# Reordering the pipelined attention loop: each score half-step wrapped around the row-maxima products, with the turns behind the first block

**Profiler page.** The page is one execution under the profiler, slowest core; times in us unless marked ns, Lnnn a source line. Parts: engine busy times, 40 slices in busy tenths (PEclk is TensorE's granted clock), DMA queues, the critical chain, the costliest instruction groups (busy, mean ns, idle before and its releaser), DMA issues.

```text
span 364.8 us, 5662 instructions
## 1 busy us (share of the span) xinstructions
PE 309.6 (85%) x1874; PEld 208.5 (57%) x1874; DVE 246.8 (68%) x622; ACT 168.6 (46%) x331; POOL 103.2 (28%) x190
## 2 busy tenths in 40 slices
PE   3899889999898869999999999879247679999990
PEld 2657668888686635565565566456133345566540
DVE  4464998886579795786987987953776324454457
ACT  2544463714522136887787787735705012222101
POOL 2422753109560121111111110030137602333413
PEclk9999969999999995999999999968856579999995
DMA  6810000004943059933103100000002232231047
GB/s 175 351 24 2 0 0 4 0 0 179 344 105 82 2 216 410 340 44 81 39 3 75 43 2 2 0 2 1 0 33 105 73 92 62 82 102 53 25 136 239
DMA packets 18922, 32.14 MB, mean 88 GB/s; under 512 B 3886, under 2 KB 14969, under 8 KB 18255
## 3 DMA queue, kind: packets, MB, share of 16 engines
q1 hardware_dynamic: 17278, 27.85, 24.3%
q0 software_dynamic: 1536, 3.68, 2.8%
q10 hardware_dynamic: 80, 0.26, 0.2%
HBM read 18.54 MB, written 9.70 MB: 77 GB/s over the span
## 4 chain that ended last, share of the span: by engine, by line
PE 61%; DVE 24%; issue 5%; ACT 5%; DMA 2%; POOL 2%; SPq 0%; POOLq 0%; ACTq 0%; DVEq 0%
PE psum L1439 8%; PE psum L1222 8%; PE psum L1331 7%; PE psum L1318 7%; DVE mx L836 5%; PE psum L1238 5%; PE psum L1305 4%; PE psum L1281 4%; PE psum L1456 4%; PE psum L1455 3%; PE psum L1153 2%; PE psum L1421 2%; DVE h L776 2%; PE psum L1164 2%; ACT ex L589 1%
## 5 line engine op out<-in xcount | busy, mean ns | idle before, releaser
L836 DVE TENSOR_REDUCE mx<-psum 128x4 f32<-128x1024 f32 x64 | 77.1, 1218 | 21.1 <-PE psum L1305 20.6
L589 ACT ACTIVATE ex<-psum 128x512 f32<-128x512 f32 x128 | 69.6, 597 | 26.8 <-PE psum L1318 26.4
L1318 PE MATMUL psum<-qT,kband 64*128 64x256 f32 x256 | 41.0, 333 | 2.4 <-ACT ex L589 2.4
L1318 PEld LDWEIGHTS psum<-qT,kband 64*128 64x128 f32 x256 | 29.6, 197 | 22.5 <-issue 9.9
L1331 PE MATMUL psum<-ex,vpack 128*32 128x256 f32 x512 | 36.8, 408 | 0.6 <-ACT ex L589 0.6
L1238 PE MATMUL psum<-wd,hs 128*128 128x256 f32 x128 | 33.0, 412 | 4.7 <-DVE hs L804 2.8
L1305 PE MATMUL psum<-kband,qT 64*128 64x512 f32 x128 | 29.7, 464 | 3.9 <-issue 2.3
L1222 PE MATMUL psum<-xnT,wg 128*128 128x256 f32 x128 | 30.7, 383 | 1.8 <-ACT xnT L464 1.8
L1238 PEld LDWEIGHTS psum<-wd,hs 128*128 128x128 f32 x128 | 25.8, 207 | 10.1 <-issue 3.3
L1222 PE MATMUL psum<-xnT,wu 128*128 128x256 f32 x128 | 30.2, 379 | 0.0
L445 POOL DMA_INDIRECT ypair<-yb,outrow x16 | 15.5, 972 | 43.3 <-DVE yb L1052 43.3
(11 more groups left out here) (178 smaller groups left out, 550.9 us busy)
## 6 DMA issues: line engine op xcount, KB each, us to landing
wx<-in_wx SPq DMA_DIRECT2D x1, 8160.0 KB, 24.7
kband<-kT SPq DMA_DIRECT2D x64, 64.0 KB, 2.0
xbuf<-zeros SPq DMA_DIRECT2D x1, 2176.0 KB, 8.3
etok<-xbuf SPq DMA_DIRECT2D x16, 136.0 KB, 2.1
ypair<-zeros SPq DMA_DIRECT2D x1, 2048.0 KB, 12.8
yg<-ypair SPq DMA_DIRECT2D x8, 256.0 KB, 4.1
x<-in_x SPq DMA_DIRECT2D x4, 256.0 KB, 4.5
wg<-in_wg SPq DMA_DIRECT2D x1, 1024.0 KB, 4.8
```

The lines of the kernel that those rows point to most:

```text
L589: nc.scalar.activation(ex[:, k % 2, 2 * u + v, :, :], bank[SCORE_BANKS[u]].rearrange("p (c t) -> p c t", c=CB), ACT.Exp, scale=float(HD) * ...
L836: V.tensor_reduce(mx[:, c, hd:hd + G], psum[:, b0:b0 + 2, :].rearrange("p u (v t) -> p (u v) t", v=2), AX.X, ALU.max).then_inc(s["max_done ...
L1318: mm = M.matmul(bank[SCORE_BANKS[u]][:, S * c:S * c + S], kband[rows, b % 2, kv, v, c * P:c * P + P], qT2[rows, kv, :], start=True, stop=True)
```

**Timings so far.**

- median of 3 runs: 371.65 us (371.5 to 372.06)
- profiled execution: 366.5 us, its span 364.8 us
- PE busy: 309.6 us (85%)
- DVE busy: 246.8 us (68%)
- ACT busy: 168.6 us (46%)
- POOL busy: 103.2 us (28%)

**Computes.**

```python
xn = layernorm(x)                                  # (4, 256, 256): 32 query heads of 8
qh = xn.reshape(B, S, KV=8, G=4, D=8)              # 4 query heads share one key/value head
kh = vh = ctx_512.reshape(B, T=256, KV=8, D=8)
scores  = einsum('bkgsd,bktd->bkgst', qh, kh) / sqrt(8)
weights = softmax(scores, axis=-1)
out     = einsum('bkgst,bktd->bkgsd', weights, vh)
x = x + tanh(g_xattn[1]) * out.reshape(B, S, 256)
```

**Change tried.** On TensorE, `s2` is now one bank at a time. A block is `s2(.., u=0)`, then both `t1` products (now `u` = 1 first), then `s2(.., u=1)`, so that neighbouring products lie on different halves of the rows. The order of a step was t1 half 0, s2 half 0, turn_second, pv, s2 half 1, t1 half 1, turn_back, turn_first. It becomes first block, turn_second or turn_first, pv, turn_back, second block. `turn_back` moves from odd steps to even ones. ScalarE copies the turned first queries behind the first two exponentials instead of behind all four. VectorE copies `turn_back`'s result between the two maxima of the same step, and the parts of the output update take new places between the maxima; one wait is added ahead of the copy.

```diff
--- before.py
+++ after.py
@@ -64,7 +64,7 @@
 
 def turn_back_step(gi):
 
-    return (group_last(gi) + LAG + 2) // 2 * 2 + 1
+    return (group_last(gi) + LAG + 3) // 2 * 2
 
 
 TURN_BACK_AT = {turn_back_step(gi): gi for gi in range(NG * B)}
@@ -584,6 +584,8 @@
                                bank[TURN_BANK].rearrange("p (k t) -> p k t", k=2)).then_inc(s["q2_copied"], 1)
 
             def weight_exp(k, v):
+                if not 0 <= k < STEPS:
+                    return
                 for u in range(2):
                     act.wait_ge(s["s2_mm"], G * k + 2 * v + u + 1)
                     nc.scalar.activation(ex[:, k % 2, 2 * u + v, :, :],
@@ -614,16 +616,14 @@
             def attend(n):
 
                 k = n - LAG
-                if 0 <= k < STEPS:
-                    weight_exp(k, 0)
+                weight_exp(k, 0)
                 if n % 2 == 1 and 0 <= (n - 3) // 2 < PAIRS:
                     q2_copy((n - 3) // 2)
+                if n % 2 == 0 and n // 2 + 1 < PAIRS:
+                    q1_copy(n // 2 + 1)
                 if k - 1 in GROUP_AT:
                     pv_copy(GROUP_AT[k - 1])
-                if 0 <= k < STEPS:
-                    weight_exp(k, 1)
-                if n % 2 == 0 and n // 2 + 1 < PAIRS:
-                    q1_copy(n // 2 + 1)
+                weight_exp(k, 1)
 
             q1_copy(0)
             for n in range(STEPS + LAG + 2):
@@ -848,6 +848,8 @@
             def bt_copy(gi):
                 k0, k1 = GROUPS[gi % NG]
                 dve.wait_ge(s["bt_tr"], gi + 1)
+                if gi >= NG and gi % NG == 0:
+                    dve.wait_ge(s["o_scaled"], CB * gi // NG)
                 V.tensor_copy(outs[:, :, :, k0:k1, :].rearrange("p c g k d -> p (c g) (k d)"),
                               bank[TURN_BANK][:, 0:S].rearrange("p (c w) -> p c w", w=HW)[:, :, 0:VW * (k1 - k0)]
                               ).then_inc(s["bt_copied"], 1)
@@ -876,20 +878,23 @@
 
             def attend(n):
 
-                work = []
-                if n - 1 in TURN_BACK_AT:
-                    work.append(lambda: bt_copy(TURN_BACK_AT[n - 1]))
+                if n < STEPS:
+                    row_max(n, 0)
+                if n in TURN_BACK_AT:
+                    bt_copy(TURN_BACK_AT[n])
                 b, late = divmod(n - LAG - 2 - NKV, NKV)
-                if 0 <= b < B and late < 3:
-                    steps = x3_steps(b)
-                    work += [steps[0:1], steps[1:3], steps[3:5]][late]
-                for half in range(2):
-                    if n < STEPS:
-                        row_max(n, half)
-                    for step in work[:1] if half == 0 else work[1:]:
-                        step()
-                if n % 2 == 1 and n < STEPS:
-                    set_max(n // 2)
+                steps = x3_steps(b) if 0 <= b < B and late < 3 else None
+                if steps and late > 0:
+                    steps[2 * late]()
+                if n < STEPS:
+                    row_max(n, 1)
+                    if n % 2 == 1:
+                        set_max(n // 2)
+                if steps and late == 0:
+                    steps[0]()
+                    steps[1]()
+                elif steps and late == 1:
+                    steps[3]()
 
             def xT3_copy(b):
                 dve.wait_ge(s["xT3_tr"], b + 1)
@@ -1293,6 +1298,8 @@
                 turn_queries(i, "q2_tr")
 
             def t1(n, c):
+                if n >= STEPS:
+                    return
                 q, kv = n // NKV, n % NKV
                 if kv == 0 and c == 0:
                     pe.wait_ge(s[f"band_ld{q % 2}"], 16 * 4 * G * (q // 2 + 1))
@@ -1300,26 +1307,29 @@
                     pe.wait_ge(s["max_done"], 2 * n - 1 + c)
                 if n % 2 == 0 and c == 0:
                     pe.wait_ge(s["q1_copied"], n // 2 + 1)
-                for u in range(2):
+                for u in (1, 0):
                     rows = slice(PAIR_ROWS * u, PAIR_ROWS * u + PAIR_ROWS)
                     mm = M.matmul(bank[MAX_BANKS[c][u]][:], qT1[rows, kv, c * P:c * P + P],
                                   kband[rows, q % 2, kv, :, :].rearrange("p v t -> p (v t)"), start=True, stop=True)
                 mm.then_inc(s["t1_mm"], 1)
 
-            def s2(k, v):
+            def s2(k, v, u):
+                if not 0 <= k < STEPS:
+                    return
                 b, kv = k // NKV, k % NKV
-                if kv % 2 == 0 and v == 0:
+                if kv % 2 == 0 and v == 0 and u == 0:
                     pe.wait_ge(s["q2_copied"], k // 2 + 1)
-                for u in range(2):
-                    if 2 * k + v >= 1:
-                        pe.wait_ge(s["exp_done"], G * k + 2 * v + u - 1)
-                    rows = slice(PAIR_ROWS * u, PAIR_ROWS * u + PAIR_ROWS)
-                    for c in range(CB):
-                        mm = M.matmul(bank[SCORE_BANKS[u]][:, S * c:S * c + S], kband[rows, b % 2, kv, v, c * P:c * P + P],
-                                      qT2[rows, kv, :], start=True, stop=True)
-                    mm.then_inc(s["s2_mm"], 1)
+                if 2 * k + v >= 1:
+                    pe.wait_ge(s["exp_done"], G * k + 2 * v + u - 1)
+                rows = slice(PAIR_ROWS * u, PAIR_ROWS * u + PAIR_ROWS)
+                for c in range(CB):
+                    mm = M.matmul(bank[SCORE_BANKS[u]][:, S * c:S * c + S], kband[rows, b % 2, kv, v, c * P:c * P + P],
+                                  qT2[rows, kv, :], start=True, stop=True)
+                mm.then_inc(s["s2_mm"], 1)
 
             def pv(k):
+                if not 0 <= k < STEPS:
+                    return
                 b, kv = k // NKV, k % NKV
                 pe.wait_ge(s["exp_done"], G * k + G)
                 gi = NG * b + kv // GV
@@ -1342,28 +1352,25 @@
             def attend(n):
 
                 k = n - LAG
-                if n < STEPS:
-                    t1(n, 0)
+                s2(k, 0, 0)
+                t1(n, 0)
+                s2(k, 0, 1)
                 if n < 2:
                     for r in range(2):
                         down_product(B - 1, 1, 4 * n + r)
-                if 0 <= k < STEPS:
-                    s2(k, 0)
                 if n % 2 == 1 and 0 <= (n - 3) // 2 < PAIRS:
                     turn_second((n - 3) // 2)
-                if 0 <= k - 1 < STEPS:
-                    pv(k - 1)
-                if 0 <= k < STEPS:
-                    s2(k, 1)
-                if n < STEPS:
-                    t1(n, 1)
+                if n % 2 == 0 and n // 2 + 1 < PAIRS:
+                    turn_first(n // 2 + 1)
+                pv(k - 1)
+                if n in TURN_BACK_AT:
+                    turn_back(TURN_BACK_AT[n])
+                s2(k, 1, 0)
+                t1(n, 1)
+                s2(k, 1, 1)
                 if n < 2:
                     for r in range(2):
                         down_product(B - 1, 1, 4 * n + 2 + r)
-                if n in TURN_BACK_AT:
-                    turn_back(TURN_BACK_AT[n])
-                if n % 2 == 0 and n // 2 + 1 < PAIRS:
-                    turn_first(n // 2 + 1)
 
             def logits(part):
                 c0, c1 = PARTS[part]
```

**Estimate beforehand.** A loop from TensorE through ScalarE's exponentials was taken to set the pace. 14 pairs x 0.29 = 4.1 us plus 3.6 for about 9 turn_backs, less a little, made about 7 us: 378.5 us, range 373.0 to 382.5.

**Effect.** The edit cost 2.4% of the run time.

| | before | after |
|---|---|---|
| median | 371.57 us (4 runs, 367.27 to 372.06) | 376.66 us (4 runs, 376.10 to 378.79) |
| ratio | | 1.0242 (95% interval 1.0198 to 1.0285) |
| profiled span | 364.8 us | 375.0 us |
| PE busy | 309.6 us (85%) | 312.0 us (83%) |
| DVE busy | 246.8 us (68%) | 248.4 us (66%) |

The change is slower: the interval of the ratio lies above 1. Its size is less certain. The ratio says 2.4%, the medians are 5.1 us apart, which is 1.4%, and the profiled execution of the kernel before (366.5 us) was faster than all four of its timed runs, so the spans differ by more, 10.2 us. Ratios leave out runs that lie over 1.5% above the fastest run of the same kernel.

A forecast was written before the change was run, and what follows sets the result against it.

The forecast's parts named there:

- the loop goes through the exponentials: Score products, exponentials, next half's score products, pv: ScalarE's part sets TensorE's pace; steps 3.11 and 3.68 us before.
- The length of the new step: Each step with a turn behind block one, in front of pv: 2.11 + 0.43 + 1.00 = 3.54 us.
- turn_back's price: turn_back, hidden beside the exponentials before, comes on top: roughly 0.4 us each, about 9 of them, 3.6 us.
- The reading of the old long step: Old 3.68 us step: turn_second adds 0.43 before pv, and turn_first overshoots the exponentials' gap a little.
- The forecast of +0.29 a pair: A pair of steps grows from 6.79 to 7.08 us; over 14 full pairs 4.1 us.
- The way to the other side: Better overlap across row halves, first exponential 0.2 to 0.3 us earlier, pair 6.4 us, 366 us; faster given 0.13.

The follow-up runs named there:

- A second comparison: The changed kernel itself, unaltered, timed once more against the kernel before: 1.0224 of it (1.0116 to 1.0331), median 378.57 us against 368.74.

**Why the change made the kernel slower, and where the prediction was right and where not.**

**The main cause: turns were moved out of a gap and onto the loop that sets the pace.** The second half of a step's score products, its two exponentials, the next first half, a turn, pv (the weights times the values) and the second half again form a loop through TensorE and ScalarE. While the exponentials run, TensorE has spare time, and before the change turn_first and turn_back stood there, where they held up neither pv nor the next second half. The change put both behind the first half, where every instruction on TensorE delays pv or the next second half. Measured from the start of one pv to the next, the step that had no turn on the loop grew from 3.11 to 3.58 us, and each turn_back added another 0.37, to 3.95. Over the 20 steps from the fifth pv to the 25th this is 74.19 us against 67.92, and of those 6.3 us, 10 pairs x 0.36 + 7 turn_backs x 0.37 make 6.2. With only the new places of turns and copies and the old order of products, the 20 steps took 74.08 us; with only the new order of products they took 68.02. So the places are the cause, and the interleaving is none. No run puts turn_first alone back: its part is what is left with turn_back back in the gap, 71.45 us against 67.92, or 0.35 a pair. Nor does a run part the new places of the turns from those of the copies; that the turns cost the time rests on the timeline, where the step is made up of TensorE's work and the exponentials.

**That the loop goes through the exponentials, as forecast, is shown.** With exponentials of half the length the changed kernel's 20 steps fell from 74.19 to 67.00 us, with TensorE's work unchanged. The Trainium skill, page "ScalarE: Activation LUTs", section "What ACT_TABLE_LOAD costs", gives an activation with immediate scale and bias 186 ns plus 0.833 ns an element and lets two in a row overlap by about 93 ns. By that, an estimate, two of 512 take 1.13 us and two of 256 0.71 us; the traces agree to 0.05 us, with 1.09 and 0.66 us.

**The length of the new step was right.** Forecast was 2.11 us from second block to turn, 0.43 for the turn, 1.00 for pv, 3.54 in all. Measured are 2.10, 0.46 and 1.00 to 1.01, 3.57 to 3.58.

**turn_back's price was right.** Forecast was roughly 0.4 us each, about nine times. The changed kernel has nine steps of 3.94 or 3.95 us, and with turn_back put back beside the exponentials every step took 3.56 to 3.58 us and 20 steps 2.74 us less, 0.39 for each of seven.

**The reading of the old long step was wrong.** The prediction said that turn_first overshot the gap a little and so made the step with turn_second 3.68 us. What held it was ScalarE's copy of turn_first's result. It stood behind all four exponentials and ended at 210.64; turn_second, which needs the same bank, started at 210.79, 2.25 us after the second half's products, where the end of the first half alone would allow 2.10. In the kernel before turn_first did make the first half start later, 1.47 and not 1.38 us after the second half, but not end later (2.18 and 2.17 us, by modelled ends). With only the order of the products changed the step stayed at 3.69 us, and with ScalarE's copy cut to half as well it fell to 3.57. The change moves this copy ahead of the last two exponentials and so wins that 0.1 us back in every pair: +0.47 on the step that gained a turn, -0.11 on the other, +0.36 a pair. The forecast of +0.29 a pair was a little small because it had the turn at 0.43.

**The way to the other side did not come.** It was that products on different halves of the rows would overlap much better when they are interleaved and shrink the blocks. The six products of the second half kept TensorE for 0.67 us in the old order (208.54 to 209.21) and for 0.67 us in the new one (209.75 to 210.42, with only the order of products changed), and the first exponential, which was to start 0.2 to 0.3 us earlier, started 0.54 us after them in both. The Trainium skill, page "TensorEngine Tiling (Array Packing)", section "Key Properties", says that tiles operate independently and can load weights and multiply in parallel. This trace agrees: a score product on one half of the rows and a maxima product on the other start at 203.87 and 203.88. But the old order also had neighbours on different halves, at the maxima pair and where the score products change banks, and the total is the same. A second block that were shorter without an earlier exponential would have bought only more waiting, since TensorE already stands idle for 0.54 us until the first exponential ends.

**The rest of the span.** The profiled spans differ by 10.2 us: 1.5 up to the fifth pv, 6.3 in the 20 steps, 0.4 in the three steps behind them and 2.0 from there to the end. What the opening costs was not settled. In both kernels the granted clock fell to its lower level, 1.2 GHz, after 134 us, where TensorE had little to do (busy for 0.36 us of the 2 us from 134 to 136 before, 0.52 in the changed kernel), and it came back at different times. Busy time in stretches of 2 us, with the granted clock after the engines as a share of 2.4 GHz, the kernel before and then the changed one:

```profile
144.00:146.00 2.00, 2.00 (x16) 1.24 (x18) 1.21 (x1) 1.36 (x3) 0.00 (x0) 0.66 1.04 413
```

```profile
144.00:146.00 2.00, 1.89 (x10) 1.60 (x10) 1.93 (x4) 1.55 (x3) 0.00 (x0) 0.50 1.03 409
...
148.00:150.00 2.00, 1.60 (x11) 1.32 (x12) 0.99 (x1) 1.28 (x3) 0.00 (x0) 0.83 1.02 402
```

It is back at 2.4 GHz from within 144 to 146 us on in the kernel before, and from within 148 to 150 in the changed one. In a second profile of the same changed kernel the fifth pv came 3.1 us later than before and not 1.5, so this stretch varies from run to run by as much as it differs. At the end of the attention the last two turn_backs now both stand behind the last pv, where before only one did: from the start of the last pv to the end of VectorE's last copy of a turn_back it is 4.12 us and not 2.35. In the changed kernel:

```profile
263.58 1.94 PE L1341 MATMUL psum<-ex,vpack 128*32 128x256 f32 x16 [0.73 <-ACT ex L591]
265.44 0.69 PE L1349 MATMUL psum<-ident,pvT 128*128 128x128 f32 x2
...
266.70 0.66 PE L1349 MATMUL psum<-ident,pvT 128*128 128x128 f32 x2 [0.57 <-DVE outs L853]
267.39 0.31 DVE L853 COPY outs<-psum 128x144 f32<-128x144 f32 x1 [0.84 <-PE psum L1349]
```

The last pv starts at 263.58 and the last copy ends at 267.70. In the kernel before, the same lines; the second attention there ends with this copy at 257.39, and not at about 246:

```profile
255.04 1.07 PE L1331 MATMUL psum<-ex,vpack 128*32 128x256 f32 x16 [0.55 <-ACT ex L589]
...
256.60 0.44 PE L1339 MATMUL psum<-ident,pvT 128*128 128x128 f32 x2 [0.49 <-ACT pvT L597]
257.08 0.31 DVE L851 COPY outs<-psum 128x144 f32<-128x144 f32 x1 [2.17 <-PE psum L1339]
```

Part of that is also the clock. In the window of the last pv, first the changed kernel and then the kernel before, the granted clock (behind the engines) is 0.50 and 1.00:

```profile
263.58:265.44 1.86, 1.86 (x16) 0.59 (x17) 0.00 (x0) 0.00 (x0) 0.00 (x0) 0.50 0.00 0
```

```profile
255.04:256.10 1.06, 1.06 (x16) 0.41 (x16) 0.00 (x0) 0.00 (x0) 0.00 (x0) 1.00 0.00 0
```

The last pv took TensorE 1.86 us (263.58 to 265.44), where at the higher level one takes 1.00 to the start of what follows. No run separates the two. Behind the last copy the two kernels take the same, 107.4 us before and 107.3 in the changed one, so the 2.0 us lie between the 28th pv and this copy.

**The total.** The forecast was 378.5 us, 6.9 over the median before, in a range of 373.0 to 382.5. The medians are 376.66 and 371.57, 5.1 us apart. The ratio of 1.0242 would be 9.0 us on 371.57; why it lies above the quotient of the medians, 1.014, is not shown here. A second comparison gives 1.0224 (1.0116 to 1.0331). The sign and the mechanism are settled, the size of the total only to within some microseconds, so that 6.9 lies between the two is no proof of the sum. What bears the sum out are its terms: 0.36 measured for 0.29 a pair, and 0.37 for 0.4 a turn_back.

**What to carry to other kernels.**

An engine that the page shows 85% busy, and a stage 96% (61.51 of the 64 us from 160 to 224 in the kernel before), can still be paced by a loop through another engine: follow one iteration from instruction to instruction and ask of each whether it stands on the loop or beside it. Short instructions such as transposes are free only in the place where the engine waits anyway; before making that place emptier, look at what will stand on the loop instead. When two uses share one bank, the copy that empties it can be the thing that sets the start of the second use, even if the trace shows the engine busy up to it.

**What the hardware showed that was not expected.**

Two 512-column and four 256-column products on halves of the rows took 0.67 us in both orders, start to start of what followed. With a granted clock of 1.00 of 2.4 GHz pv's 16 products took 1.00 us to the start of what follows, with 0.50 they took 1.86. Taking half the columns off an exponential saved 0.2 us of about 0.54, off a copy 0.21 of 0.59.
